# A bias term as a full-height matmul, and smaller first pieces at two FFN starts

**Trace summary.** How to read it: one execution, slowest core, us unless ns; L and a number is a source line. 1 busy time by engine, 2 the same in 40 slices (tenths; PEclk the granted TensorE clock), 3 DMA queues, 4 the chain that set the end, 5 groups by cost and what they waited for, 6 DMA issues and landing times. The chain is left out here.

```text
span 1153.5 us, 18187 instructions
## 1 busy us (share of the span) xinstructions
PE 1062.2 (92%) x6527; PEld 704.8 (61%) x6550; DVE 750.1 (65%) x1340; ACT 512.5 (44%) x881; POOL 640.9 (56%) x345
## 2 busy tenths in 40 slices
PE   5999999999629989999999999899995799998898
PEld 4888888888516656666666666456763444443343
DVE  5665456654319757777777777236968477877785
ACT  3322223222101656666777666651110555553553
POOL 3434455344440979999999999555753113100373
PEclk9999999999955989999999999899997799999899
DMA  5987777856699896768888673449996353100876
GB/s 203 318 258 234 221 276 256 270 170 197 207 178 188 187 225 150 180 158 180 182 180 194 151 178 101 124 126 236 312 287 172 96 224 122 36 1 3 322 240 219
DMA packets 129619, 218.08 MB, mean 189 GB/s; under 512 B 29320, under 2 KB 55688, under 8 KB 128330
## 3 DMA queue, kind: packets, MB, share of 16 engines
q1 hardware_dynamic: 129546, 217.12, 68.1%
HBM read 134.76 MB, written 77.74 MB: 184 GB/s over the span
## 5 line engine op out<-in xcount | busy, mean ns | idle before, releaser
L775 ACT ACTIVATE a_probs<-a_banks 128x512 f32<-128x512 f32 (+2 forms) x512 | 233.9, 535 | 131.6 <-PE a_banks L991 106.6
L712 POOL TENSOR_TENSOR a_pair_sums<-a_probs,a_probs 128x2048 f32<-128x2048 f32 x48 | 223.6, 4658 | 66.3 <-ACT a_probs L775 57.6
L850 DVE TENSOR_REDUCE a_max<-a_banks 128x2 f32<-128x512 f32 x192 | 123.3, 685 | 53.8 <-PE a_banks L962 53.5
L991 PE MATMUL a_banks<-a_queries,a_keys 97*128 97x512 f32 x384 | 148.1, 429 | 10.4 <-ACT a_probs L775 5.7
L962 PE MATMUL a_banks<-a_keys,a_queries 96*128 96x256 f32 x384 | 86.0, 319 | 32.7 <-DMA a_queries<-q_split 32.7
L967 PE MATMUL a_banks<-a_keys,a_queries 96*128 96x512 f32 (+1 forms) x256 | 114.7, 462 | 0.0
L846 DVE CUSTOM_DVE_ANT_0 a_masked_scores<-a_banks,kept_mask 128x384 f32<-128x384 f32 (+1 forms) x128 | 79.5, 621 | 50.0 <-PE a_banks L967 49.7
L850 DVE TENSOR_REDUCE a_max_parts<-a_banks 128x1 f32<-128x512 f32 x128 | 87.9, 687 | 24.8 <-PE a_banks L967 20.9
L962 PEld LDWEIGHTS a_banks<-a_keys,a_queries 96*128 96x128 f32 x384 | 70.3, 205 | 54.5 <-DMA a_queries<-q_split 33.4
L1347 POOL TENSOR_TENSOR d_out<-d_out,f_x 128x512 f32<-128x512 f32 x28 | 42.6, 1548 | 99.1 <-DVE d_out L1375 99.1
L225 POOL TENSOR_SCALAR p_x<-p_x,p_neg_mean,p_rstd 128x512 f32<-128x512 f32 x32 | 28.2, 895 | 121.9 <-DVE p_rstd L330 121.9
(11 more groups left out here) (166 smaller groups left out, 2205.2 us busy)
## 6 DMA issues: line engine op xcount, KB each, us to landing
a_keys<-k_split SPq DMA_DIRECT2D x48, 512.0 KB, 8.5
a_queries<-q_split SPq DMA_DIRECT2D x48, 512.0 KB, 14.3
f_x<-x_scratch SPq DMA_DIRECT2D x14, 1024.0 KB, 7.8
p_c<-in_ctx_dram SPq DMA_DIRECT2D x8, 1024.0 KB, 8.8
p_x<-in_x_dram SPq DMA_DIRECT2D x8, 1024.0 KB, 10.9
v_scratch<-p_v_stage SPq DMA_DIRECT2D x16, 512.0 KB, 9.0
k_split<-p_stage_hi SPq DMA_DIRECT2D x16, 512.0 KB, 4.3
k_split<-p_stage_lo SPq DMA_DIRECT2D x16, 512.0 KB, 5.4
```

The costliest lines, as they stand in the source:

```text
L712: pool.tensor_tensor(PP[u % 2], PR[2 * c % 4], PR[(2 * c + 1) % 4], ALU.add).then_inc(paired, 1)
L775: act.activation(PR[kt % 4][:, j, 0:w], STB[:, n % NST, 0:w], ACT.Exp, scale=SCALE).then_inc(edone, 1)
L850: dve.tensor_reduce(out, src, AX.X, ALU.max).then_inc(wfree, 1)
L991: op = pe.matmul(out.rearrange("p (c t) -> p c t", t=SIT), keys, q, start=True, stop=True)
```

**Timings so far.**

| what | value |
|---|---|
| time, median of 3 runs | 1152.42 us (1151.9 to 1155.57) |
| profiled execution, its own time / its span | 1155.27 us / 1153.5 us |
| TensorE busy, share of the span | 1062.2 us, 92% |
| VectorE, ScalarE, GpSimd busy | 65%, 44%, 56% |
| mean granted TensorE clock | 0.951 of full speed |
| granted clock, 886 to 905 us / 1062 to 1077 us | 0.57 / 0.66 |
| first rounding pass, gate and up (2048 per partition) | 896.09 us, takes 1.28 us |
| first turning matmuls / copies of the turned chunk (2) | 899.37 us, 1.89 us / 900.44 us, 1.94 us |
| first gate matmul / last up matmul starts its group | 902.84 us / 1061.32 us |
| first rounding pass, down / the copy behind it starts | 1067.39 us / 1068.71 us |

**Task.**

```python
x = x + xattn(layernorm(x), ctx, Wq, bq, Wk, bk, Wv, bv, Wo, bo)   # ends in: out @ Wo + bo
x = x + ffn(layernorm(x), clip_x, clip_down, w_gate, w_up, w_down)
# ffn:
xq = quant(x, clip_x)            # scale = sigmoid(clip) * max(|x|) / 127 over the whole tensor; round, clip to int8 range
h  = quant(silu(xq @ Wg.T) * (xq @ Wu.T), clip_down)   # again one scale from the maximum of the whole tensor
return h @ Wd.T                  # weights quantised by row
```

**Modification.** In the output projection the bias tile and the tile of ones get 128 rows instead of 33; both are set to zero, and two memsets write the ones into rows 0 and 32. In gate and up the first chunk is rounded, copied to bf16 and turned in two halves, and of the two copies of the turned chunk one goes to VectorE. The maximum over a chunk's last three tiles is taken in two pieces (2 tiles, then 1). In down the first chunk's first group of four tiles is split into one tile and three. The rest of the diff renumbers semaphore values.

```diff
-GROUPS = ((0, 4), (4, 8), (8, IT))
+GROUPS = ((0, 4), (4, 8), (8, IT - 1), (IT - 1, IT))
+DOWN = [((0, 1), (1, 4), (4, 8), (8, IT))] + [((0, 4), (4, 8), (8, IT))] * (NCH - 1)
...
-        BR, BT, BIAS = (mem.stack(f"a_bias{i}", 0, 1, TILE + i * C, [DH + 1, C], dt) for i, dt in enumerate((F32, F32R, F32R)))
-        ONER, ONE = (mem.stack(f"a_one_rows{i}", 0, 1, TILE + 3 * C + i * P, [DH + 1, P], dt) for i, dt in enumerate((F32, F32R)))
+        BR, BT, BIAS = (mem.stack(f"a_bias{i}", 0, 1, TILE + i * C, [P, C], dt) for i, dt in enumerate((F32, F32R, F32R)))
+        ONER, ONE = (mem.stack(f"a_one_rows{i}", 0, 1, TILE + 3 * C + i * P, [P, P], dt) for i, dt in enumerate((F32, F32R)))
...
-                    pool.memset(ONER, 1.0).then_inc(bset, 1)
+                    pool.memset(ONER, 0.0).then_inc(bset, 1)
+                    pool.wait_ge(bset, 2)
+                    for r in (0, DH):
+                        pool.memset(ONER[r:r + 1], 1.0).then_inc(bset, 1)
+                    pool.wait_ge(bset, 4)
...
-            quantise(0, 0)
-            copies(0, 0)
+            for h in range(2):
+                act.wait_ge(rounded, h + 1)
+                act.activation(XQ[0][:, 2 * h:2 * h + 2], XI[0][:, 2 * h:2 * h + 2], ACT.Copy).then_inc(xq, 1)
+            act.wait_ge(turned, 1)
+            act.activation(XQT[0][:, 0:2, :], TB[:, 0], ACT.Copy).then_inc(copied, 1)
...
-                reduce(n, slot, 2)
+                reduce(n, slot, len(GROUPS) - 1)
...
-            passes(0, 0)
+            for h in range(2):
+                dve.tensor_scalar(XI[0][:, 2 * h:2 * h + 2], X[0][:, 2 * h:2 * h + 2], F.ix[:, 0:1], None,
+                                  ALU.mult).then_inc(rounded, 1)
...
+            dve.wait_ge(turned, 2)
+            dve.tensor_copy(XQT[0][:, 2:4, :], TB[:, 1]).then_inc(copied, 1)
...
+            def turn_first():
+                for h in range(2):
+                    pe.wait_ge(xq, h + 1)
+                    for i in range(2):
+                        for k in range(2):
+                            for t in range(2 * h, 2 * h + 2):
+                                op = pe.transpose(TB[:, i, k, t * P:(t + 1) * P],
+                                                  XQ[0][:, t, (2 * i + k) * P:(2 * i + k + 1) * P], K.ident_b[:])
+                        if h:
+                            op.then_inc(turned, 1)
...
-                for gi, (a, b) in enumerate(GROUPS):
-                    act.wait_ge(rounded, NG * n + gi + 1)
-                    act.activation(HQ[n % 2][:, a:b, :], HI[(NG * n + gi) % 2][:, 0:b - a, :], ACT.Copy).then_inc(hq, 1)
+                for gi, (a, b) in enumerate(DOWN[n]):
+                    act.wait_ge(rounded, done(n, gi) + 1)
+                    act.activation(HQ[n % 2][:, a:b, :], HI[done(n, gi) % 2][:, 0:b - a, :], ACT.Copy).then_inc(hq, 1)
```

More of the change, by code:

```diff
@@ L811, in _ @@
                         act.wait_ge(ldb, 32)
-                        act.wait_ge(bset, 2)
+                        act.wait_ge(bset, 4)
                         act.activation(BIAS[0:1], BR[0:1], ACT.Copy).then_inc(bhi, 1)
@@ L1148, in _ @@
             for u in range(2):
-                sp.wait_ge(xq, u + 1)
+                sp.wait_ge(xq, u + 2)
                 load(2 + u, u)
@@ L1157, in _ @@
                 for u in range(2):
-                    s.reach(sp, xq, 2 * b + 3 + u)
+                    s.reach(sp, xq, 2 * b + 4 + u)
                     load(2 * b + 4 + u, u)
@@ L1183, in quantise @@
             def quantise(n, u):
-                act.wait_ge(rounded, n + 1)
+                act.wait_ge(rounded, n + 2)
                 act.activation(XQ[u][:], XI[u][:], ACT.Copy).then_inc(xq, 1)
@@ L1223, in reduce @@
                 dve.wait_ge(hd, IT * n + b)
-                dve.tensor_reduce(F.hmax[:, bass.ds(3 * n + gi, 1)], F.h[:, slot, a:b, :], AX.XY, ALU.max,
+                dve.tensor_reduce(F.hmax[:, bass.ds(len(GROUPS) * n + gi, 1)], F.h[:, slot, a:b, :], AX.XY, ALU.max,
                                   apply_absolute_value=True).then_inc(red, 1)
@@ L1257, in _, with turn @@
         def _(pe):
-            def turn(n, u, first=False):
-                pe.wait_ge(xq, n + 1)
+            def turn_first():
[8 more added lines that the diff above has]
+                            op.then_inc(turned, 1)
+            def turn(n, u):
+                pe.wait_ge(xq, n + 2)
                 for i in range(2):
-                    if not first:
-                        pe.wait_ge(copied, 2 * (n - 1) + i + 1)
+                    pe.wait_ge(copied, 2 * (n - 1) + i + 1)
                     for k in range(2):
@@ L1284, in _ @@
             scale_on_tensor(pe, K, SX)
-            turn(0, 0, True)
+            turn_first()
             chunk(0, 0, False, True)
@@ L1314, in down @@
         blk = s.block()
-        NG = len(GROUPS)
+        done = lambda n, gi=0: sum(len(g) for g in DOWN[:n]) + gi
         LAST = NCH - 1
@@ L1326, in _ @@
             for u in range(2):
-                sp.wait_ge(rounded, NG * (u + 1))
+                sp.wait_ge(rounded, done(u + 1))
                 sp.dma_start(F.h[:, u], spill[u].rearrange("p (t q) -> p t q", t=IT)).then_inc(back[u], 16)
@@ L1362, in quantise @@
                     dve.wait_ge(back[n - RES], 16)
-                for gi, (a, b) in enumerate(GROUPS):
-                    q = NG * n + gi
+                for gi, (a, b) in enumerate(DOWN[n]):
+                    q = done(n, gi)
                     if q >= 2:
@@ L1400, in tile @@
                 if t == 0:
-                    for gi, (a, _) in enumerate(GROUPS):
+                    for gi, (a, _) in enumerate(DOWN[n]):
                         if k == a:
-                            pe.wait_ge(hq, NG * n + gi + 1)
+                            pe.wait_ge(hq, done(n, gi) + 1)
                 op = pe.matmul(BK[:, n % 2, t, :], HQ[n % 2][:, k, t * P:(t + 1) * P], F.wd[:, k, :], start=k == 0,
```

**Effect.** Change in run time: -0.34%.

The changed kernel takes 1151.03 us (median of 20 runs, 1147.93 to 1153.11) where the kernel before takes 1154.33 us in the same series (20 runs, 1151.74 to 1158.25). The ratio is 0.9966, with a 95% interval from 0.9956 to 0.9977: 3.9 us faster, between 2.7 and 5.1 us (the ratio's distance from 1 times 1154.33 us; the medians alone differ by 3.3 us). The profiled execution took 1152.52 us, with a span of 1150.7 us.

What follows compares the result with a forecast made beforehand. Output projection was taken as paced by GpSimd, ScalarE and loads, gate and up and down by TensorE once started. Gains of 0.5 + 1.5 + 2.2 - 0.1 = 4.1 us gave 1148.3 us, range 1146.0 to 1150.8 us.

Steps and rivals of the forecast that it cites:

- the full-height bias matmul saves 0.4 us of TensorE time a bank: Output projection: a bias matmul of full height saves about 0.4 us a bank, some 13 us of TensorE time over 32 banks.
- almost none of it reaches the end: Output projection: GpSimd, ScalarE and loads pace the stage, so TensorE finishes chunks sooner and then waits for the next operand.
- 0.5 us of it is left in the last chunk: Last output chunk: VectorE waited 0.48 us for a bias matmul at its third sum; 0.5 us counted as gain.
- gate and up starts 1.5 us earlier and keeps it: Start of gate and up: rounding and copy halved and overlapped, two copies side by side, half the turning hidden; 1.5 us.
- down starts 2.2 us earlier and keeps it: Start of down: rounding and copy of one tile take about 1.0 us instead of 3.2 us, saving 2.2 us.
- the first four down matmuls at half clock cover the copy of the next three tiles: Start of down: four matmuls at that start's half clock cover the copy of the next three tiles.
- the maximum over the last three tiles, taken in two pieces, costs 0.1 us: Split last maximum: its pieces run back to back on VectorE and cost 0.1 us.
- TensorE, idle between output chunks, might be held at half clock for the whole last chunk: Last output chunk: half clock adds about 6 us, ending at 1154.5 us; chance of slower by over 0.3%: 0.07.

**Why the prediction came close, and where its terms were off.**

The main cause is shown. The gain of the change, ratio 0.9966, comes from the earlier starts of the two FFN stages: with both of them (and the split maximum) and the bias rows left as they were the kernel measured 0.9961 (0.9944 to 0.9978), and with the bias rows changed alone 1.0004 (0.9989 to 1.0019), so that at most 1.3 us can be theirs. TensorE reaches its first gate matmul 1.7 us and its first down matmul 2.2 us sooner behind their scales, by the means of the traces.

- *That the full-height bias matmul saves 0.4 us of TensorE time a bank, and that almost none of it reaches the end.* Both hold. The pitch of a bank, from one bias matmul to the next, fell from 3.34 to 2.95 us, and TensorE's waiting for operands in the output projection rose from 4.3 to 12.6 us. An early chunk still took GpSimd, ScalarE and VectorE 12.9 us (13.0 us before), and later ones also waited for their loads. The Trainium skill, page "TensorEngine Tiling (Array Packing)", section "Key Properties", says that changing the tiling mode drains TensorE. The gaps of 0.32 and 0.43 us around the 33-row matmul, 0.23 us with 128 rows, agree with that, though no row names a mode and the cause of the gaps is not shown.
- *That 0.5 us of it is left in the last chunk.* Not confirmed as a size. From GpSimd's last division to the next scale, the three kernels with the new rows take 34.74 to 34.77 us and the five with the old rows 34.75 to 35.35 us: 0 to 0.6 us, 0.3 us by the means. The timed run can't tell it from nothing. It goes with the clock: in the three traces with the old rows where the first bank of the last chunk ran at half clock throughout, VectorE waited 0.26 to 0.48 us for a later bank and the tail was 35.1 to 35.4 us. In the two where full clock came within that bank it waited for none, and the tail was the same as with the new rows. The changed kernel had that whole bank at half clock and still no wait.
- *That gate and up starts 1.5 us earlier and keeps it.* The first gate matmul comes 1.7 us earlier (6.85 us after the reduction of the scale instead of 8.5 us), and by the means of four traces each 1.3 us of it are kept; the half clock behind it lasted 0.8 us longer by the same means. The start alone measured 0.9990 (0.9978 to 1.0002), about 1.2 us.
- *That down starts 2.2 us earlier and keeps it.* The start is right: 3.08 us after the reduction instead of 5.2 us on average. From the start of the rounding, the first tile took 1.2 us where four took 3.3 us. The term that missed is what is kept, and with it the unsaid assumption that the half clock behind the start is the same before and after. With the new start it lasts 5.2 us in three traces of three; with the old one 5.5 and 5.9 us in two traces, and 3.0, 3.3 and 3.8 us in three others. So the earlier start is worth 0.9 to 2.5 us in a pair of traces, and 1.6 us by the means. The start alone measured 0.9985 (0.9969 to 1.0001); without it the rest of the change measured 0.9986 (0.9971 to 1.0001).
- *That the first four down matmuls at half clock cover the copy of the next three tiles.* They do, to within 0.1 us.
- *That the maximum over the last three tiles, taken in two pieces, costs 0.1 us.* It gains 0.06 us, since its first piece begins while the last product is still being finished.
- *That TensorE, idle between output chunks, might be held at half clock for the whole last chunk.* The clock did fall more often: in the third and the seventh output chunk, behind waits of 2.1 and 3.4 us, matmuls started 0.43 us apart for 3.0 to 3.4 us. The twelve matmuls of the first bank of each of these chunks took 4.45 us instead of 2.7 us, which used up some 3.5 of the 12.5 us saved. VectorE waited for no bank behind them. In the last chunk only the first of four banks was slow, as in the kernel before, and VectorE did not wait for the third or fourth. What a whole last chunk at half clock would cost was not measured.

The terms off in size are thus the kept parts of two starts (1.3 and 1.6 us for 1.5 and 2.2 us), the last chunk's 0.5 us, of which 0.3 us are seen, and the split maximum's 0.1 us. The forecast was 4.1 us faster, and 3.9 us (2.7 to 5.1) were measured. That the two lie 0.2 us apart is in part luck: the stretches in the traces add up to 3.3 us, 0.8 us less than forecast, and the interval is 2.4 us wide. The gain of 0.34% is barely above the 0.3% from which the forecast counted the kernel as faster, and its interval reaches down to 0.23%. The absolute time of 1151.03 us lies just above the range given, 1146.0 to 1150.8 us: the range was laid around a kernel before at 1152.42 us of three runs, which measured 1154.33 us over twenty.

How much of the gain each start has is not settled to better than a us. The intervals of the single starts are 2.8 and 3.7 us wide and the traces few.

**What to carry to other kernels.**

Before a saving on the busiest engine is counted, look at who waits for whom in that stage: TensorE was busy nearly all through the output projection, but between the first and the last chunk VectorE never waited for one of its banks, and the 12.5 us taken off it turned into waiting and slower matmuls. Where a stage starts behind a scalar that needs everything before it, the bottleneck engine stands idle, and smaller first pieces let it start sooner; here some 3 of the 3.8 us won at the two starts reached the end of their stages, by the means of the traces. Take such a gain from several traces of each form, since the clock after an idle time differed from one trace to another.

**What the runs showed of the hardware.**

The half clock (1.2 of 2.4 GHz) after an idle time had no fixed length. Before the first down matmul TensorE had waited 3.9 us in all five traces of the old start, each of another kernel, and 7 to 14 matmuls then ran at half clock, 3.0 to 5.9 us. The Trainium skill, page "TensorE: Matmul & The Clock Gate", section "Part 1: The HAM clock gate", says that the number of slow matmuls at a kernel's start varies from run to run. In these traces it varied in the same way at a start within the kernel.

VectorE copied 1024 bf16 elements per partition out of the banks of the turned chunk in 0.69 us, where ScalarE took 1.02 us for the same size in the same trace.
